# A third score buffer, and a half-step skew between chunks, for the five chunks computed ahead of the expert units

### What does this kernel compute?

```python
def attn(x, Wq, bq, Wk, bk, Wv, bv, Wo, bo):          # x: (1, 4096, 256) after layer norm
    q, k, v = x @ Wq.T + bq, x @ Wk.T + bk, x @ Wv.T + bv
    qk = einsum('bsd,btd->bst', q, k)
    theta = 0.5 + 0.2 * sigmoid(qk) + 0.15 * tanh(qk) + 0.1 * relu(qk)
    return (softmax(theta, axis=-1) @ v) @ Wo.T + bo

def ffn(x, gate_w, gate_b, expert_w, expert_b):        # 8 experts of 256x256, two per row
    gates = softmax(x @ gate_w.T + gate_b)
    top_gates, top_idx = top_k(gates, 2)
    expert_out = einsum('bsh,eoh->bseo', x, expert_w) + expert_b
    return (take_along_axis(expert_out, top_idx) * top_gates).sum(axis=2)

xn = layernorm(x)
out = x + attn(xn) * silu(ffn(xn))
```

### What does the change do?

Chunks 1 and 4 are written to a third buffer, which is the memory of `ps_y`, the units' result in PSUM, not used until the first unit. TensorE's waits for finished chunks are set for three buffers, and the first unit's matmuls wait for five finished chunks. ScalarE takes the half tanh of chunk s ahead of the full tanh of chunk s - 1, and VectorE the maximum and the addition of chunk s ahead of `theta` of chunk s - 1, up to chunk 4. Where the functions of the six operations named `ps_s[:, s % 2]`, they now name `chunk_ps(s)`; for chunks from 5 on that is the same buffer as before, and their order is as it was.

```diff
+            third = ps_y[:].rearrange("p a t d -> p (a t) d")
+            UNITS_FROM = next(s for s in range(EARLY) if UNITS[s])
+            assert UNITS_FROM == 5
+
+            def chunk_ps(s):
+                return third if s in (1, 4) else ps_s[:, {2: 1, 3: 0}.get(s, s % 2)]
...
-                            mm = nc.tensor.matmul(ps_s[:, s % 2, kt, :], left, right, start=n == 0, stop=n == 3 * KD - 1)
+                            mm = nc.tensor.matmul(chunk_ps(s)[:, kt, :], left, right, start=n == 0, stop=n == 3 * KD - 1)
...
                 for s in range(EARLY):
-                    after(pe, b_done, s - 1)
+                    after(pe, b_done, {2: 0, 3: 1, 4: 2, 5: 3, 6: 4}.get(s, 0))
                     score(s)
                     for u in units(s):
                         if u == 0:
                             pe.wait_ge(table_ready, 1)
                             transposes(0)
+                            pe.wait_ge(b_done, UNITS_FROM)
...
                 for s in range(EARLY):
-                    if not units(s):
+                    if s < UNITS_FROM:
                         tanh_half(act, s)
-                        tanh_full(act, s)
+                    if 1 <= s <= UNITS_FROM:
+                        tanh_full(act, s - 1)
...
-                    if not units(s):
+                    if s < UNITS_FROM:
                         running_max(dve, s)
                         add_relu(s)
-                        theta(dve, s)
+                    if 1 <= s <= UNITS_FROM:
+                        theta(dve, s - 1)
                     if s == TABLE_STEP:
                         rows_gone(0)
                         unit_table()
```

More of the change, by code:

```diff
@@ L718, in tanh_half @@
                 after(act, a_done, s)
-                nc.scalar.activation(th[:], ps_s[:, s % 2], ACT.Tanh, scale=0.5).then_inc(th_done, 1)
+                nc.scalar.activation(th[:], chunk_ps(s), ACT.Tanh, scale=0.5).then_inc(th_done, 1)
             def tanh_full(act, s):
                 act.wait_ge(a_done, s + 1)
-                nc.scalar.activation(ps_s[:, s % 2], ps_s[:, s % 2], ACT.Tanh).then_inc(tz_done, 1)
+                nc.scalar.activation(chunk_ps(s), chunk_ps(s), ACT.Tanh).then_inc(tz_done, 1)
             def running_max(dve, s):
@@ L727, in running_max @@
                 if s % CPB == 0:
-                    nc.vector.tensor_scalar(zmax[:], ps_s[:, s % 2], 0.0, None, ALU.max).then_inc(c_done, 1)
+                    nc.vector.tensor_scalar(zmax[:], chunk_ps(s), 0.0, None, ALU.max).then_inc(c_done, 1)
                 else:
                     dve.wait_ge(c_done, s)
-                    nc.vector.scalar_tensor_tensor(zmax[:], ps_s[:, s % 2], 0.0, zmax[:], ALU.max, ALU.max).then_inc(c_done, 1)
+                    nc.vector.scalar_tensor_tensor(zmax[:], chunk_ps(s), 0.0, zmax[:], ALU.max, ALU.max).then_inc(c_done, 1)
             def add_relu(s):
-                nc.vector.scalar_tensor_tensor(ring[s % RING][:], ps_s[:, s % 2], 0.0, th[:], ALU.max, ALU.add).then_inc(a_done, 1)
+                nc.vector.scalar_tensor_tensor(ring[s % RING][:], chunk_ps(s), 0.0, th[:], ALU.max, ALU.add).then_inc(a_done, 1)
             def theta(dve, s):
@@ L738, in theta @@
                 er = ring[s % RING]
-                nc.vector.scalar_tensor_tensor(er[:], ps_s[:, s % 2], 1.5, er[:], ALU.mult, ALU.add).then_inc(b_done, 1)
+                nc.vector.scalar_tensor_tensor(er[:], chunk_ps(s), 1.5, er[:], ALU.mult, ALU.add).then_inc(b_done, 1)
             @block.sync
```

### Where does the old version spend its time?

How to read it: one execution, slowest core, us unless ns; L and a number is a source line. 1 busy time by engine, 2 the same in 40 slices (tenths; PEclk the granted TensorE clock), 3 DMA queues, 4 the chain that set the end, 5 groups by cost and what they waited for, 6 DMA issues and landing times.

```text
span 1001.6 us, 18612 instructions
## 1 busy us (share of the span) xinstructions
PE 925.7 (92%) x7372; PEld 909.8 (91%) x7372; DVE 673.2 (67%) x886; ACT 627.4 (63%) x777; POOL 711.8 (71%) x409
## 2 busy tenths in 40 slices
PE   5588958988799999999999999999999999999987
PEld 4578858888699999999999999999999999999876
DVE  5755775422777777677767777777767676777665
ACT  3442435544577777676767777777767677767643
POOL 3345740000498989898999989898989899998940
PEclk9778979999999999999999999999999999999988
DMA  9656535676110101011110101010101111010110
GB/s 317 228 190 211 174 100 168 197 227 200 52 38 22 49 23 43 27 38 32 33 35 31 59 11 54 22 48 23 43 27 38 32 33 42 23 38 12 37 43 11
DMA packets 53863, 75.93 MB, mean 76 GB/s; under 512 B 6033, under 2 KB 35218, under 8 KB 53394
## 3 DMA queue, kind: packets, MB, share of 16 engines
q1 hardware_dynamic: 41728, 47.72, 15.5%
q0 software_dynamic: 6144, 16.79, 5.3%
q10 hardware_dynamic: 5906, 10.24, 2.8%
HBM read 39.60 MB, written 35.13 MB: 75 GB/s over the span
## 4 chain that ended last, share of the span: by engine, by line
PE 78%; DVE 7%; DMA 6%; ACT 5%; issue 2%; POOL 1%; SPq 0%; ACTq 0%; DVEq 0%; POOLq 0%
PE ps_s L712 35%; PE ps_o L1003 12%; PE ps_o L1004 12%; PE ps_o L1005 12%; DMA expert_out_scratch<-y_sb 4%; PE ps_y L780 2%; PE ps_v L448 1%; PE ps_v L435 1%; PE ps_r L460 1%; DMA x_all<-in_x 1%; DVE stats L217 1%; DVE ring L734 1%; ACT y_sb L810 1%; PE ps_t L768 1%; DMA xr<-expert_rows_scratch 1%
## 5 line engine op out<-in xcount | busy, mean ns | idle before, releaser
L1153 POOL TENSOR_TENSOR ring<-ring,top_z 128x1024 f32<-128x1024 f32 x120 | 289.3, 2412 | 121.2 <-ACT top_z L1064 120.1
L1159 POOL TENSOR_TENSOR p_lo<-ring,p_hi 128x1024 fp32r<-128x1024 f32 x120 | 289.6, 2413 | 55.8 <-ACT p_hi L1058 55.8
L712 PE MATMUL ps_s<-xq_hi,k_hi 128*128 128x256 f32 x1024 | 294.5, 288 | 20.1 <-DVE ring L739 14.7
L1003 PE MATMUL ps_o<-vals,p_hi 128*128 128x258 f32 x1024 | 294.0, 287 | 7.8 <-DVE x_in L1092 3.9
L712 PE MATMUL ps_s<-xq_lo,k_hi 128*128 128x256 f32 x1024 | 292.1, 285 | 0.0
L712 PE MATMUL ps_s<-xq_hi,k_lo 128*128 128x256 f32 x1024 | 291.8, 285 | 0.0
L1004 PE MATMUL ps_o<-vals,p_hi 128*128 128x256 f32 x1024 | 291.4, 285 | 0.0
L1005 PE MATMUL ps_o<-vals,p_lo 128*128 128x258 f32 x1024 | 291.1, 284 | 0.0
L739 DVE SCALAR_TENSOR_TENSOR ring<-ps_s,ring 128x1024 f32<-128x1024 f32 x128 | 156.5, 1222 | 129.7 <-ACT ps_s L723 129.7
L712 PEld LDWEIGHTS ps_s<-xq_hi,k_hi 128*128 128x128 f32 x1024 | 198.4, 194 | 21.9 <-DVE ring L739 16.2
L1058 ACT CAST p_hi<-ring 128x1024 fp32r<-128x1024 f32 x128 | 134.5, 1051 | 116.4 <-PE ps_o L1005 116.3
(11 more groups left out here) (184 smaller groups left out, 1019.9 us busy)
## 6 DMA issues: line engine op xcount, KB each, us to landing
xr<-expert_rows_scratch SPq DMA_DIRECT2D x39, 256.0 KB, 3.1
expert_out_scratch<-y_sb ACTq DMA_DIRECT2D x39, 256.0 KB, 3.2
xn_t_scratch<-k_hi SPq DMA_DIRECT2D x16, 256.0 KB, 2.7
xn_t_scratch<-k_lo SPq DMA_DIRECT2D x16, 256.0 KB, 3.0
xq_hi<-xn_t_scratch SPq DMA_DIRECT2D x16, 256.0 KB, 2.6
xq_lo<-xn_t_scratch SPq DMA_DIRECT2D x16, 256.0 KB, 2.9
x_in<-in_x SPq DMA_DIRECT2D x32, 128.0 KB, 2.1
out_y<-x_in SPq DMA_DIRECT2D x32, 128.0 KB, 1.9
```

What stands on the lines that cost most here:

```text
L712: mm = nc.tensor.matmul(ps_s[:, s % 2, kt, :], left, right, start=n == 0, stop=n == 3 * KD - 1)
L1003: nc.tensor.matmul(o[:, 0:VW], hi, v[:, 0:VW], start=begin, stop=False, skip_group_check=True)
L1153: nc.gpsimd.tensor_tensor(ring[d % RING][:], ring[d % RING][:], top_z[:, d // CPB % 2].broadcast_to([P, KPC, GW]), ALU.subtract).then_inc( ...
L1159: nc.gpsimd.tensor_tensor(p_lo[:, e % PBUF], ring[e % RING][:], p_hi[:, e % PBUF].bitcast(F32), ALU.subtract).then_inc(p_lo_done, 1)
```

### What were the times without the change?

| | |
|---|---|
| time, median of 3 runs | 998.27 us (997.48 to 999.09) |
| the profiled execution | 1003.29 us, span 1001.6 us, granted TensorE clock 0.967 of full speed |
| busy in the span | PE 925.7 us (92%), DVE 673.2 (67%), ACT 627.4 (63%), POOL 711.8 (71%) |
| chain that ended last | PE 78%, DVE 7%, DMA 6%, ACT 5%; by line, the store of the units' results 4%, VectorE's addition L734 1% |
| 120.8 to 131.5 us | PE busy 7.64 of 10.70 us, granted clock 0.91 |
| 131.5 to 143.0 us | PE busy 8.82 of 11.50 us, granted clock 0.80 |
| 143.0 to 150.0 us | PE busy 2.58 of 7.00 us, granted clock 0.74 |
| 170.0 to 258.0 us (units) | PE busy 76.26 of 88.00 us, granted clock 0.96, DMA engines 0.65 |

### Faster or slower?

The kernel now needs 0.55% less time.

The kernel with the change took 992.0 us (median of 7 runs, 989.42 to 996.24) against 998.27 us (median of 7, 995.91 to 1003.14): ratio 0.9945, 95% interval 0.9920 to 0.9971, so 5.5 us faster by the ratio (2.9 to 8.0) and 6.3 us between the medians. The forecast was 993.1 us, with 991.3 to 995.8 as the range.

What follows compares the result with a forecast made beforehand. A round trip bounds the five chunks: both score buffers held until VectorE's last line, VectorE waiting 1.07 us per chunk for the full tanh. Chunk 5 starting 5.8 us earlier, less 0.6 for loads, gains 5.2: 993.1 us, range 991.3 to 995.8.

Steps and rivals of the forecast that it cites:

- Chunk 5 can start at 143.1 us: TensorE's chunk 5, waiting for chunk 2 on VectorE's list, was to start at 143.1 us against 149.02, 5.8 us earlier.
- Chunk 5 takes 4.9 us, so the units' transposes come at 148.1: Chunk 5's matmuls on TensorE were to take 4.9 us as before, with the units' first transposes at about 148.1.
- The wait for five finished chunks hardly binds, and the first load lands just in time: At the units' start: chunk 4 finished by 147.7; first load of rows out at 144.3 at best, landing at 147.2.
- 0.6 us for loads that are less far ahead: Allowance in the units for loads less far ahead: 0.6 us off the gain, leaving 5.2 us.
- Slower if the units wait longer for their stores: Units' stores: waits half as long again as ScalarE's 14.2 us would add 7.1, about 1000.2 us; chance of slower 0.03.
- The rest shifts whole: Behind the first load, the 39 units, paced by loads and stores, and TensorE's main loop both shift whole.

### Why was the prediction right?

**The main cause.** The units' first product comes 6.4 us earlier after the start of chunk 0 (28.84 us against 35.20 before), because VectorE no longer stands 1.07 us in each of five chunks waiting for ScalarE's full tanh, and because chunk 5, with a third buffer, waits for chunk 2 to be finished and no longer for chunk 3; the kernel became 5.5 us faster (ratio 0.9945, interval 0.9920 to 0.9971). Holding the units back by 5.4 us with idle VectorE work, all else as changed, brought the time back to that of the kernel before (ratio 1.0001); some 2.4 us of that, by its trace, are TensorE's lower clock behind the wait.

**Where the 6.4 us come from.** The way to the first product leads through chunk 5's matmuls, the first unit's transposes and their split by ScalarE and VectorE. Counted from chunk 0's first matmul, chunk 5 starts 5.7 us earlier (22.48 us against 28.15), takes 0.6 us less (4.28 against 4.90), and from the transposes to the product 2.08 us pass where it was 2.15. The 5.7 are VectorE's. Up to the line that lets chunk 5 start, VectorE lost four of the waits for the full tanh and one of 1.1 us for a half tanh that was late because TensorE had no free buffer; one wait of 1.15 us, for chunk 1's half tanh, was added; and there is one operation fewer, 1.14 us, since chunk 5 waits for chunk 2 instead of chunk 3. These come to 5.4 us; the rest lies in small gaps. Taken as a whole, from the maximum of chunk 0 to the end of chunk 4, VectorE's list took 153.53 - 125.14 = 28.39 us before and 147.92 - 124.97 = 22.95 after, with the same operations in it.

**The order and the buffer are worth something only together.** The prediction summed the new order and the third buffer as one; the runs show how much of the gain is either's own. With the third buffer alone the list was 1.2 us shorter and the kernel took 998.19 us against 999.33 (ratio 0.9986, interval 0.9967 to 1.0005), because VectorE still waited 1.07 us in each chunk, and the units, whose result memory is the third buffer, had to wait for the last of them. With the new order alone it took 1009.09 us (ratio 1.0098, interval 1.0061 to 1.0136): the last line of a chunk, which frees its buffer, is written later, and with two buffers the next matmuls wait for it.

**Chunk 5 can start at 143.1 us.** It started at 143.18. The sum over VectorE's list (operations 1.14 us apart, one wait, the table's 4.3) held, since after the change that list waits for nothing else. That it held to a tenth of a microsecond is in part luck: counted from the list's first operation, which came 0.17 us earlier than before, it is 18.2 us against 18.0 forecast.

**Chunk 5 takes 4.9 us, so the units' transposes come at 148.1.** This term was 0.6 us too long: it took 4.28 us (143.18 to 147.46), and the transposes came at 147.46. It starts behind an idle stretch of 3.65 us, where it was 4.42 before, and its matmuls start 0.21 us apart until 146.12 and 0.12 apart from 146.27 on; before, 0.21 lasted until 153.24, over 4.2 of its 4.9 us. The granted clock over chunk 5 was 0.65, and 0.55 before. The Trainium skill, "TensorE: Matmul & The Clock Gate", section "What's actually happening", gives TensorE two clock levels, 1.2 and 2.4 GHz, of which an idle engine has the lower; the trace agrees, with 0.21 us between matmuls behind a wait and 0.12 later.

**The wait for five finished chunks hardly binds, and the first load lands just in time.** Chunk 4 was forecast to be finished at 147.7 and was at 147.9. The wait most likely did end last ahead of the second unit's transposes, which started at 148.82, 0.90 us behind chunk 4 and 0.40 behind their rows; but the first product at 149.54 was set by the first unit's split, which ended at 149.40, so it cost nothing there. The first load went out at 144.46 (144.3 forecast), behind the scatter alone, and landed 2.7 us later (2.9 forecast, the median of the first twelve loads before; of all 39 it is 3.1). That is 147.2, as forecast, 0.3 us before the first transposes.

**0.6 us for loads that are less far ahead.** No run shows this cost: after the change no load ended a wait on the way to the first product. With the 0.6 us by which chunk 5 was shorter, the sum was too small by 1.2 us at the first product (6.4 against 5.2). The measured gain, known to 2.6 us either way, does not tell the two apart, so the small distance between 993.1 and 992.0 does not bear these terms out.

**Slower if the units wait longer for their stores.** They did not. From 143 to 262 us ScalarE waited 11.0 us for stores, against 14.2 before, in the one trace of each kernel (total, times, longest):

```profile
ACT y_sb L819 <- DMA expert_out_scratch<-y_sb: 11.0, 16, 2.5
```

**The rest shifts whole.** This was the claim with least behind it, since the units are paced in part by transfers. It held within the noise: 6.4 us ahead of the units became 5.5 (2.9 to 8.0) at the end. A delay of 11.8 us ahead of the units' first product raised the ratio by 0.0120, 12.0 us, and one of 5.4 us by 0.0056, 5.6 us, each known to between 3 and 4 us. In both, the lower clock behind the wait cost some 2.4 us besides, which the runs do not tell from the shift. With the new order alone the first product came 13.8 us later and the kernel took 9.8 us longer (6.1 to 13.6), so there a part was taken up; why stays open.

**What the two profiles alone would have told wrongly.** They are 13.9 us apart. From the first product to the main loop's first chunk (chunk 7) they show 96.6 us before and 92.1 after, and from there to the end 749.0 and 746.0. With the third buffer alone and with the two delays, kernels whose code behind the first product is that of the change, the same stretches took 95.4, 93.8 and 95.4 us, and 748.7, 748.6 and 751.3. In these three the lower clock behind a wait makes 1.2 to 2.4 us of the first figure. The two stretches together differ by 7.4 us between the two profiles; the 29 runs of the kernel before alone spread over 9.8 us (994.29 to 1004.10). So the 7.4 us are of the size by which single executions differ, and no effect of the change is shown there. Two lines stand for the ends of these stretches, TensorE's first matmul of chunk 7 before and after:

```profile
252.65 0.58 PE L712 MATMUL ps_s<-xq_hi,k_hi 128*128 128x256 f32 x1 [3.80 <-DMA xq_lo<-xn_t_scratch]
```

```profile
241.66 0.53 PE L720 MATMUL ps_s<-xq_hi,k_hi 128*128 128x256 f32 x1 [4.82 <-DMA xq_lo<-xn_t_scratch]
```

**The same idle gap in every turn.** VectorE's gap of 1.07 us repeated in all five chunks, and one more buffer in PSUM left it at 1.07; it went only when the order of the operations gave VectorE something to do in it. The buffer was then needed to feed that order. The Trainium skill, "Perfetto Trace Analysis", section "Optimization Strategy", says that a gap which repeats on the engine that should be busy can mean too little SBUF or PSUM for the next tile. By these runs that was one half of the matter here.

### What carries over to other kernels?

Where one engine hands a tile to another and takes it back, put the next tile's first half into the wait for the hand-back, and give that skew the buffer that it needs in the same change: each part alone moved the time by little, or made it worse by 1%. Size the gain by the list of the engine that will have no wait left, and look for the next thing that the following stage needs (here its first rows, which landed only 0.3 us before they were read), since a larger gain would have ended there. Where the profile names one releaser for a wait on two things, compare its own time with the start: the rows named here had landed 0.40 us before. A shift of some 5 to 12 us ahead of the long stage arrived at the end about whole, as far as 3 to 4 us of noise can tell, and two single profiles showed twice as much as the medians did.

### What was not expected of the hardware?

How long TensorE kept the lower clock did not follow the length of the idle stretch ahead of it. With the third buffer alone, behind 5.03 us, the matmuls of the first unit ran 0.21 us apart until 155.96 us and those of the second 0.12. With the units held back by 5.4 us, behind only 4.37 us, they ran 0.21 us apart from 155.71 to 160.6, over most of two units. In the ten microseconds from the first product on the granted clock was 0.73 with this delay, 0.87 with the buffer alone and 1.00 with the whole change. The forecast of the run with the delay had set 1.5 us aside for it; the first two units took 5.8 us to the third unit's transposes (155.34 to 161.15), and 3.4 before the change (156.07 to 159.44), so it was nearer 2.4.
